# Values of three attentions as whole tiles, in turns with the rotations in the second; step sizes of a selective scan computed on GpSimd

**Trace summary.** How to read it: one execution, slowest core, us unless ns; L and a number is a source line. 1 busy time by engine, 2 the same in 40 slices (tenths; PEclk the granted TensorE clock), 3 DMA queues, 4 the chain that set the end, 5 groups by cost and what they waited for, 6 DMA issues and landing times. The chain is left out here.

```text
span 3124.4 us, 63571 instructions
## 1 busy us (share of the span) xinstructions
PE 2582.2 (83%) x24406; PEld 1799.2 (58%) x24406; DVE 1749.3 (56%) x3336; ACT 1067.8 (34%) x1779; POOL 1213.7 (39%) x1004
## 2 busy tenths in 40 slices
PE   4776599798779599977899989778898888966598
PEld 4456599733665489945799967323333333323597
DVE  5453300183824722217777731359999999997222
ACT  2333144300622011122333332256665566632122
POOL 3012155370213023303566610036666666663154
PEclk9997699898989599988999998888999999998699
DMA  5100366600001146510000030111111111110365
GB/s 132 34 7 2 100 165 162 158 1 11 3 14 47 40 124 153 124 36 8 3 5 4 5 97 1 29 38 41 45 48 44 45 44 43 46 44 0 103 158 128
DMA packets 87584, 179.08 MB, mean 57 GB/s; under 512 B 15446, under 2 KB 51338, under 8 KB 83850
## 3 DMA queue, kind: packets, MB, share of 16 engines
q1 hardware_dynamic: 65850, 153.84, 18.0%
q0 software_dynamic: 21504, 22.03, 3.8%
HBM read 154.06 MB, written 23.35 MB: 57 GB/s over the span
## 5 line engine op out<-in xcount | busy, mean ns | idle before, releaser
L2359 POOL TENSOR_TENSOR ms_H<-ms_H,ms_Cs 128x512 f32<-128x512 f32 x384 | 487.5, 1298 | 312.8 <-DVE ms_H L2569 312.8
L2436 PE MATMUL ms_y<-ms_H,ident 128*128 128x512 f32 x768 | 416.6, 659 | 121.8 <-POOL ms_H L2359 69.7
L2436 PEld LDWEIGHTS ms_y<-ms_H,ident 128*128 128x128 f32 x768 | 141.8, 203 | 379.3 <-POOL ms_H L2359 279.0
L2504 ACT ACTIVATE xnT<-ms_dt,m3x_A 128x504 f32<-128x504 f32 x384 | 267.0, 712 | 201.1 <-DVE ms_H L2569 197.0
L2569 DVE TENSOR_TENSOR_SCAN ms_H<-xnT,ms_x 128x512 f32<-128x512 f32 x256 | 296.9, 1200 | 6.4 <-ACT xnT L2504 6.1
L1206 POOL TENSOR_TENSOR nw_T<-nw_N,nw_i 128x384 f32<-128x384 f32 x192 | 188.4, 1013 | 101.3 <-DVE nw_N L1320 94.8
L2563 DVE TENSOR_TENSOR ms_x<-ms_w,ms_du 128x512 f32<-128x512 f32 x256 | 163.8, 685 | 17.2 <-PE ms_w L2398 14.3
L1463 PE MATMUL f1e_u<-f1e_xT,f1e_wu 96*128 96x256 f32 x768 | 171.0, 383 | 0.9 <-ACT f1e_xT L1489 0.9
L1463 PEld LDWEIGHTS f1e_u<-f1e_xT,f1e_wu 96*128 96x128 f32 x768 | 147.2, 192 | 21.1 <-issue 1.3
L1279 ACT ACTIVATE nw_Q<-nw_p 128x384 f32<-128x384 f32 x192 | 94.2, 491 | 187.2 <-PE nw_p L1225 187.2
L2569 DVE TENSOR_TENSOR_SCAN ms_H<-xnT,ms_w 128x512 f32<-128x512 f32 x128 | 152.6, 1192 | 0.0
(11 more groups left out here) (516 smaller groups left out, 4922.6 us busy)
## 6 DMA issues: line engine op xcount, KB each, us to landing
ms_Cs<-ms_C SPq DMA_DIRECT2D x128, 256.0 KB, 3.3
f1e_wu<-in_f_up SPq DMA_DIRECT2D x16, 1152.0 KB, 7.7
f0e_wu<-in_f_up SPq DMA_DIRECT2D x24, 576.0 KB
f0e_wd<-in_f_down SPq DMA_DIRECT2D x24, 576.0 KB
f3e_wu<-in_f_up SPq DMA_DIRECT2D x16, 768.0 KB, 5.5
f1e_wd<-in_f_down SPq DMA_DIRECT2D x16, 576.0 KB, 8.7
tok_xt<-in_x SPq DMA_DIRECT2D x16, 480.0 KB, 4.2
f3e_wd<-in_f_down SPq DMA_DIRECT2D x16, 384.0 KB, 6.0
```

Source lines behind the costliest of these rows:

```text
L2359: nc.gpsimd.tensor_tensor(H[:, q % RD], H[:, q % RD], Cs[:, n % RC], ALU.mult).then_inc(s.hc, 1)
L2436: nc.tensor.matmul(py[c][:], R.ident[:], H[:, (n * DC + c) % RD], start=(n == 0), stop=(n == NS - 1)).then_inc(s.yy, 1)
L2504: nc.scalar.activation(seqs(dA[:, q % RA])[:, :, 1:], seqs(dts[:, b, c])[:, :, 1:], ACT.Exp, scale=A[:, c, n:n + 1]).then_inc(s.ea, 1)
```

**Starting point.**

| what | value |
|---|---|
| time, median of 3 runs | 3124.51 us (3122.81 to 3130.44) |
| profiled execution, its time | 3126.46 us |
| its span | 3124.4 us |
| PE busy | 2582.2 us, 83% |
| VectorE (DVE) busy | 1749.3 us, 56% |
| ScalarE (ACT) busy | 1067.8 us, 34% |
| GpSimd (POOL) busy | 1213.7 us, 39% |
| scan, one block (2161 to 2255 us): DVE, PE, POOL, ACT busy of 94.00 | 90.12, 80.90, 60.82, 55.12 us |
| scan, product with C on POOL | 487.5 us, 384 of 1298 ns |
| rotations on POOL in the second attention | 48 of 1270 ns to 1273 ns |

**Computes.**

```python
h = h + _L0_attn_ref(_layernorm(h), ...)     # 12 heads of 16, bias
...
def _L1_attn_ref(x, ...):                    # 12 heads of 64, rotary positions
    Q = jnp.einsum('btc,hcd->bthd', x, W_Q) + b_Q
    K = jnp.einsum('btc,hcd->bthd', x, W_K) + b_K
    V = jnp.einsum('btc,hcd->bthd', x, W_V) + b_V
    Q = _apply_rope(Q, cos, sin)             # xr*c - xi*s, xr*s + xi*c
    K = _apply_rope(K, cos, sin)
...
h = h + _L2_attn_ref(_layernorm(h), ...)     # 12 heads of 16, no bias
...
def _mamba(x, ...):                          # twice: forward and on the flipped tokens
    xc, z = jnp.split(x @ in_w.T, 2, axis=-1)
    u = jax.nn.silu(conv_b + sum(conv_w[:, k] * xpad[:, k:k + L, :] for k in range(4)))
    dtx, Bm, Cm = jnp.split(u @ xproj_w.T, [dt_rank, dt_rank + n], axis=-1)   # n = 16
    dt = jax.nn.softplus(dtx @ dt_w.T + dt_b)
    dA = jnp.exp(dt[..., None] * -jnp.exp(A_log))
    dBu = dt[..., None] * Bm[:, :, None, :] * u[..., None]
    # h = dA_t * h + dBu_t ;  y = sum_n h * C_t, token by token
    y = (y + u * Dp) * jax.nn.silu(z)
    return y @ out_w.T
```

**Patch.** The first and the third attention compute the values of a whole tile (both images, both halves of the heads) in one product, and VectorE stores its four quarters. The second does the same for one half of the heads at a time, in a function of its own, where rounds of four such products alternate with three items of queries and keys; ScalarE stores them and GpSimd adds the bias in place. In the scan, GpSimd takes over the step sizes (dt and dt u), now double-buffered, and two steps of the split, ScalarE the other two; the preparations are ordered anew, the gate's silu(z) goes into the block that uses it, and ScalarE reads the step sizes' PSUM bank twice (Relu and Abs). The output projection loads two of its three weight tensors itself.

```diff
-                                    lo = t * P + (q + i) * SEQ
-                                    nc.tensor.matmul(out(n), R.top[:, lo:lo + SEQ], wv[:, 0, e * cols:(e + 1) * cols],
-                                                     start=True, stop=False, skip_group_check=True)
-                                for n in beside(four, block_of):
-                                    t, q = tiles[n - nT]
-                                    lo = t % 4 * P + (q + i) * SEQ
-                                    last = nc.tensor.matmul(out(n), rest_of(R, t // 4, lo, lo + SEQ),
-                                                            wv[side(t // 4), 1, e * cols:(e + 1) * cols],
-                                                            start=False, stop=True, skip_group_check=True)
+                        for n in four:
+                            t = tiles[n - nT]
+                            nc.tensor.matmul(ps[n % 8][:, 0:2 * cols], R.top[:, t * P:(t + 1) * P], wv[:, 0],
+                                             start=True, stop=False)
+                        for n in beside(four, block_of):
+                            t = tiles[n - nT]
+                            last = nc.tensor.matmul(ps[n % 8][:, 0:2 * cols], rest_of(R, t // 4, t % 4 * P, t % 4 * P + P),
+                                                    wv[side(t // 4), 1], start=False, stop=True)
...
+            @block.vector
+            def _(dve):
+                if bt is not None:
+                    dve.wait_ge(weights.wv_loaded, have)
+                for n, t in enumerate(tiles):
+                    dve.wait_ge(s.mm, nT + n + 1)
+                    for b in range(2):
+                        for e in range(2):
+                            dst = V[64 * e:64 * e + 64, t, b]
+                            src = ps[(nT + n) % 8][64 * b:64 * b + 64, e * cols:(e + 1) * cols]
+                            if bt is None:
+                                last = nc.vector.tensor_copy(dst, src)
+                            else:
+                                last = nc.vector.tensor_tensor(dst, src, bv[64 * b:64 * b + 64, e * cols:(e + 1) * cols], ALU.add)
+                    last.then_inc(s.v, 1)
...
+    cols = V.shape[3]
+    items = [(pair, b) for pair in pairs for b in range(NB)]
+    units = [(8 * a + 4 * c + j, e) for a in range(2) for j in range(4) for c in range(2) for e in range(2)]
+    ROUNDS = len(units) // 4
+    EACH = len(items) // ROUNDS
+    with Mem(nc, tag) as m:
...
+        pq = [m.ps(f"q{k}", [P, 512]) for k in range(4)]
+        pv = [m.ps(f"v{k}", [P, 512]) for k in range(4)]
...
+            @block.tensor
+            def _(pe):
+                def heads(n):
+                    (pair, b) = items[n]
+                    if n >= 2:
+                        pe.wait_ge(s.made, 4 * (n - 1))
+                    for k, g in enumerate(pair):
+                        out = pq[(2 * n + k) % 4][:]
+                        nc.tensor.matmul(out, w[:, 0, g * P:(g + 1) * P], R.top[:, b * BLK:(b + 1) * BLK],
+                                         start=True, stop=False)
+                        last = nc.tensor.matmul(out, w[side(b), 1, g * P:(g + 1) * P], rest_of(R, b), start=False, stop=True)
+                    last.then_inc(s.mm, 1)
+                def values(first):
+                    four = range(first, first + 4)
+                    if first >= 4:
+                        pe.wait_ge(s.v, first)
+                    for n in four:
+                        t, e = units[n]
+                        nc.tensor.matmul(pv[n % 4][:, 0:cols], R.top[:, t * P:(t + 1) * P], wv[:, 0, e * cols:(e + 1) * cols],
+                                         start=True, stop=False)
+                    for n in beside(four, lambda n: units[n][0] // 4):
+                        t, e = units[n]
+                        last = nc.tensor.matmul(pv[n % 4][:, 0:cols], rest_of(R, t // 4, t % 4 * P, t % 4 * P + P),
+                                                wv[side(t // 4), 1, e * cols:(e + 1) * cols], start=False, stop=True)
+                    last.then_inc(s.mv, 4)
+                pe.wait_ge(weights.w_loaded, 32)
+                heads(0)
+                heads(1)
+                pe.wait_ge(weights.wv_loaded, 48)
+                for k in range(ROUNDS):
+                    values(4 * k)
+                    for n in range(EACH * k + 2, min(EACH * k + EACH + 2, len(items))):
+                        heads(n)
+            @block.scalar
+            def _(act):
+                for n, (t, e) in enumerate(units):
+                    act.wait_ge(s.mv, n + 1)
+                    for b in range(2):
+                        last = nc.scalar.activation(V[64 * e:64 * e + 64, t, b], pv[n % 4][64 * b:64 * b + 64, 0:cols], ACT.Copy)
+                    last.then_inc(s.v, 1)
+            @block.gpsimd
+            def _(pool):
+                def add_bias(k):
+                    pool.wait_ge(s.v, 4 * k + 4)
+                    for t in sorted({t for t, e in units[4 * k:4 * k + 4]}):
+                        nc.gpsimd.tensor_tensor(V[:, t], V[:, t], bv[:].unsqueeze(1).broadcast_to([P, 2, cols]),
+                                                ALU.add).then_inc(s.vb, 1)
+                pool.wait_ge(weights.wv_loaded, 48)
+                for n, (pair, b) in enumerate(items):
+                    rows = slice(b * BLK, (b + 1) * BLK)
+                    pool.wait_ge(s.made, 4 * n + 2)
+                    nc.gpsimd.tensor_tensor(outs[pair[0]][:, rows], product(n, 0), product(n, 1),
+                                            ALU.subtract).then_inc(s.turned, 1)
+                    pool.wait_ge(s.made, 4 * n + 4)
+                    nc.gpsimd.tensor_tensor(outs[pair[1]][:, rows], product(n, 2), product(n, 3),
+                                            ALU.add).then_inc(s.turned, 1)
+                    if n % EACH == EACH - 1:
+                        add_bias(n // EACH)
...
-PE_X, PE_DT = 10, 12
-PE_D = (9, 11, 15)
-ACT_Z = 12
-ACT_IN, ACT_CONV, ACT_SILU, ACT_X, ACT_DT, ACT_LN = 1, 7, 9, 11, 13, 15
-DVE_SPLIT, DVE_DT = 11, 15
+PE_IN, PE_CONV, PE_X, PE_DT, PE_Z = 0, 3, 7, 9, 12
+PE_D = (6, 8, 15)
+ACT_IN, ACT_CONV, ACT_SILU, ACT_X, ACT_DT, ACT_LN, ACT_Z = 1, 4, 6, 8, 10, 12, 13
+ACT_CUT = 11
+POOL_FIRST, POOL_LAST, POOL_STEP = 8, 11, 12
+Uses = namedtuple("Uses", "x z conv row dt")
+FIRST, LATER = Uses(0, 3, 6, 9, 10), Uses(0, 10, 3, 6, 7)
...
     def load(self, sp, I):
         sp.dma_start(self.wo[:], I["m_wo"]).then_inc(self.loaded, 16)
-        sp.dma_start(self.wb[:], I["m_bo_w"]).then_inc(self.loaded, 16)
-        sp.dma_start(self.rows[:], I["m_rows"].unsqueeze(0).broadcast_to([P, 3, D])).then_inc(self.loaded, 16)
...
+                def first_rest(j, b):
+                    pool.wait_ge(s.pj, j + 1)
+                    nc.gpsimd.tensor_tensor(rest[0:3 * BC], rest[0:3 * BC], parts[:, b], ALU.subtract).then_inc(s.r1, 1)
+                def last_part(j, b):
+                    pool.wait_ge(s.v, j + 1)
+                    nc.gpsimd.tensor_tensor(parts[2 * BC:3 * BC, b], rest[2 * BC:3 * BC], mid[2 * BC:3 * BC],
+                                            ALU.subtract).then_inc(s.bcp, 1)
+                    pool.wait_ge(s.bcp, j + 1)
+                def step_size(j, b, c):
+                    pool.wait_ge(s.ln, j + 1)
+                    nc.gpsimd.tensor_tensor(dts[:, b, c], dts[:, b, c], ln[:, c], ALU.add).then_inc(s.dt, 1)
+                def step_u(j, b, c):
+                    pool.wait_ge(s.dt, j * DC + (c + 1))
+                    nc.gpsimd.tensor_tensor(du[:, b, c], dts[:, b, c], us[:, b, c], ALU.mult).then_inc(s.du, 1)
...
                             nc.gpsimd.tensor_tensor(H[:, q % RD], H[:, q % RD], Cs[:, n % RC], ALU.mult).then_inc(s.hc, 1)
+                        if not last_block and n == POOL_FIRST:
+                            first_rest(i + 1, 1 - b)
+                        elif not last_block and n == POOL_LAST:
+                            pool.wait_ge(s.hc, i * ST + (n + 1 + RC) * DC)
+                            last_part(i + 1, 1 - b)
+                        elif not last_block and n == POOL_STEP:
+                            step_size(i + 1, 1 - b, 0)
+                            step_size(i + 1, 1 - b, 1)
+                        elif not last_block and n == POOL_STEP + 1:
+                            step_size(i + 1, 1 - b, 2)
+                            step_u(i + 1, 1 - b, 0)
+                        elif not last_block and n == POOL_STEP + 2:
+                            step_u(i + 1, 1 - b, 1)
...
                         if not last_block:
-                            if n < XZ:
-                                product_in(i + 1, n)
-                            elif n < XZ + DC:
-                                convolve(i + 1, n - XZ)
+                            if PE_IN <= n < PE_IN + DC:
+                                product_in(i + 1, n - PE_IN)
```

(127 more changed lines are left out.)

99 lines of the change are left out of this document (40 added, 59 removed).

**Estimate beforehand.** Each of four stretches has its own bound, VectorE in the scan and for the first and third attentions' stores; 14 + 6.5 + 29 + 48 - 3, about 95 us less, gives 3030 us, range 3008 to 3064.

**Effect.** Run time went down by 1.7%.

The changed kernel takes 3071.3 us (median of 4, 3066.74 to 3076.4), the kernel before 3127.48 us beside it: ratio 0.9825, 95% interval 0.9808 to 0.9842. That is 56 us less; the forecast was 95 us less, with a range of 3008 to 3064 us. The profiled execution has a span of 3064.9 us, 59.5 less than before.

What follows compares the result with a forecast made beforehand.

Steps and rivals of the forecast that it cites:

- The second attention: Its queries, keys and values projection: TensorE about 100 us, stage 106 us instead of 135.4, a gain of 29 us.
- The values of the first and third attentions: Whole-tile products, then VectorE's quarter-tile stores bound: first attention about 24 us, 14 gained; third 21.9 to about 15.5, 6.5 gained.
- The scan: VectorE bounds each block and loses 7.4 us, 52 over seven blocks; counted as 48 us gained.
- waits for a buffer that GpSimd frees late: In the scan, GpSimd's insertions can make VectorE wait for a buffer, so 48 us is counted, not 52.
- The output projection: At the kernel's end it now loads its weights itself: 3 us lost.

**Why the prediction was wrong.**

The time went the way that was forecast, but 56 us instead of 95. The main cause of the gain is the scan: with the changed scan and output projection alone, and all attentions as before, the kernel took 51.5 us less. The main cause of the shortfall is one term, the second attention, which makes 36 of the missing 39 us; the other errors nearly cancel.

**The second attention, 29 us forecast, 7 us lost: the step that failed.** The prediction gave TensorE 66.7 us for queries and keys and half of the values' 66.7, about 100 us in all, as if the time of a product were its own wherever it stands. The new function issues, for each item, a product over 128 rows and then the one over the remaining 64 into the same bank, and then the same for the other half of the pair. TensorE was busy 68.2 us with these products before and 107.9 after, and VectorE, with 65 us of its own, waited 73.6 us for them. Making only this change of order in the kernel before, with its eight banks and its other engines untouched, cost 38 us (one run); issuing two items together in the new function, four products over 128 rows and then four over 64, won 19.5 us and brought the 64-row products from 53.9 back to 23.8 us. Two things are lost: in fours, 64-row records start in pairs 7 ns apart, and each change between 128 and 64 rows puts the next two records 0.52 to 0.53 us apart where 0.43 is usual. The Trainium skill, "TensorE: Matmul & The Clock Gate", Part 3 on row and column tiling, has products of different row groups run concurrently with starts some 4 ns apart; this trace shows such pairs, at 7 ns. The Trainium skill, "TensorEngine Tiling (Array Packing)", Key Properties, says "Mode switching requires drain"; the 0.1 us that each of the next two records loses here fits that. How the loss divides between the two was read from the starts of records, not from a run: the run that was to separate them (64-row products in the order of the banks) still formed the pairs and took 3124.16 us, no change.

The extra 39.7 us of TensorE are enough for the whole distance between the forecast and the measured time of this stage (143.8 us less 39.7 is 104.1, an estimate, against 106 forecast). That such a time can be reached is not shown. With the items issued in pairs the stage took 127.4 us: TensorE was busy for 107 of 128 us, and now its products (12.6 us) and its weight loads (24.6 us) wait for VectorE: the two items fill all four banks for queries and keys, which VectorE has to empty first. No run had the products in fours in this function and more than four banks for queries and keys.

**The values of the first and third attentions, 14 and 6.5 us forecast, 9.6 and 1.6 measured: mechanism right, terms mis-sized.** TensorE's products shrank as forecast and the quarter stores became the bound. The forecast priced a store by VectorE's busy time divided by the number of stores before (0.49 us for 384 columns, 0.29 for 192) and so came to 0.30 us for a quarter of 192 columns, 19 us for 64 of them, and to about 11.5 us for those of 96 columns in the third (15.5 less a start of 4). But before, the stores stood in fours, and each began before the last had ended: one lasted 547 or 347 ns, yet four took 1.95 or 1.15 us. The quarter stores did not overlap. One over 64 partitions and 192 columns lasted 356 ns and one of 96 columns 256, and the 64 took 23.9 and 17.5 us. The 347 ns that a single store of 192 columns lasted would have given 22 us for the first attention (an estimate). Why the quarters do not overlap no run shows. That the two attentions together gain is shown by two kernels that both have the changed scan and the second attention as before: with the first and third in the new form the time was 3064.74 us, without it 3073.91.

In the third, the granted clock of TensorE averaged 0.79 over the stretch (1.00 before). From 1399 to 1403 us it was 0.50, the lower of its two levels (1.2 GHz), after TensorE had been busy for 2.4 of the 4 us before. Since VectorE's stores never waited there once they had begun, this cost nothing that the trace shows.

**The scan, 48 us forecast, 44.4 measured, with 5.0 more at its start: right in size and bound, but the waits came elsewhere.** VectorE did bound: in one block before (2161.5 to 2257.1 us) it was busy for 92.0 of 95.7 us, and the mean block fell from 95.7 to 89.4 us as its operations left. Of what left (52.7 us: 33.2 for the step sizes, 19.5 for the split of B's rows), some came back as waits, which grew from 24.0 to 35.3 us. The prediction allowed for waits for a buffer that GpSimd frees late; what grew was the wait for ScalarE's exponentials (6.1 to 15.8 us), the wait for GpSimd's dt u at the ends of the blocks (7.0 us, new) and 4.2 us that the trace puts down to no engine, while the wait for B's rows shrank from 14.3 to 8.3. Putting the two step size operations back on VectorE cost 17.6 us, not their full 28.7, since the 7.0 and the 4.2 us of waiting went with it. So the step sizes' share is shown by a run; that the rest comes from the split's leaving is reckoned from VectorE's busy time and waits, and no run separates it from the new order of the preparations. GpSimd's products with C were not slowed by their new neighbours (1270 ns, before 1298).

**The output projection, 3 us lost forecast, 5 gained: wrong sign.** With its weights still on their way, GpSimd began its first addition 4.0 us after VectorE's first sum of the two directions; before, the two had begun together. But that addition is off the path. What is on it are VectorE's sums, on which TensorE's next products wait. VectorE's sums and GpSimd's additions, before and after:

```profile
L2691 DVE TENSOR_TENSOR m_yg<-m_yg x12: 676/2284/2332, 2825.8 to 2843.7; 128x512 f32<-128x512 f32 x12
L2627 POOL TENSOR_TENSOR xn<-xn,m_rows x4: 1800/2244/2248, 2825.8 to 2832.0; 128x768 f32<-128x768 f32 x4
PE mo_o L2646 <- DVE m_yg L2691: 9.9, 1, 9.9
```

```profile
L2782 DVE TENSOR_TENSOR m_yg<-m_yg x12: 680/682/692, 2771.1 to 2777.7; 128x512 f32<-128x512 f32 x12
L2717 POOL TENSOR_TENSOR xn<-xn,mo_rows x4: 1800/1803/5003, 2775.1 to 2783.5; 128x768 f32<-128x768 f32 x4
PE mo_o L2736 <- DVE m_yg L2782: 5.0, 1, 5.0
```

Columns are min, median and max ns, then first and last start; the last line of each is TensorE's wait for these sums (total us, times, longest). Before, the engines took turns: seven of the twelve sums took 2.3 us, the five after GpSimd's last addition 0.68. After, all twelve took 0.68 to 0.69 us, also the five that began while GpSimd's first addition was under way; it was this addition that took 5.0 us in place of 1.8. With VectorE ahead it was GpSimd that waited, and the late weights had put VectorE ahead. TensorE's wait fell by 4.9 us, which is the gain of this stretch. The Trainium skill, "GPSIMD Engine Reference", Specifications, has GpSimd's SBUF interfaces shared with VectorE, with contention for VectorE's instructions with two SBUF inputs, which these have; the trace agrees, and shows either engine slowed. No run put the loads back by themselves, so that the whole 5 us come from this is read from the trace only.

**What to carry to other kernels.**

A product on fewer rows was cheap here only in company: before interleaving stages, look in the timeline for how TensorE's records stand now (in fours, in pairs), and keep those groups together in the new order. When an operation is cut in quarters, size the parts by how long a single operation of that width lasts, and not by busy time over count, which is too low where the operations had overlapped. When work leaves the bounding engine, subtract the wait for its result as well, above all where the result is needed at a block's border. When two engines add in SBUF at the same time, ask which of them begins first.

**What the runs showed of the hardware that was not expected.**

- In one run, 64-row records stood in pairs also when the two halves are issued low, low, high, high: 13 ns apart and every 0.416 us, against 7 ns and 0.422 us for low, high, low, high. Which record belongs to which half the trace does not tell.
- VectorE's sums of two SBUF inputs and GpSimd's additions in SBUF slowed each other, and which one paid depended on the order: with both begun at once they took turns (2284 and 2248 ns, against 682 and 1800 without the other); with seven of VectorE's sums ahead, GpSimd's addition took 5003 ns and ended 1.7 us after the twelfth.
- VectorE's products that read PSUM beside GpSimd's kept their time in the scan (673 to 700 ns over 256 of them, GpSimd busy 65 of 86 us), while one that reads twice from SBUF took 1757 ns alone, 2041 ns after state 14 with the step sizes back on VectorE, and 2702 ns (median) at the block's end of the kernel before.
